# Wavelet, expert-choice and scan kernel: setup loads on two queues, weight2 streamed on four column groups, two remainder buffers

**Profiler page.** How to read it: one execution, slowest core, us unless ns; L and a number is a source line. 1 busy time by engine, 2 the same in 40 slices (tenths; PEclk the granted TensorE clock), 3 DMA queues, 4 the chain that set the end, 5 groups by cost and what they waited for, 6 DMA issues and landing times. The chain is left out here.

```text
span 2242.3 us, 40929 instructions
## 1 busy us (share of the span) xinstructions
PE 2109.8 (94%) x14462; PEld 1619.5 (72%) x14462; DVE 1297.8 (58%) x2619; ACT 1035.8 (46%) x2882; POOL 590.8 (26%) x645
## 2 busy tenths in 40 slices
PE   4999991799999989999999999999996999999999
PEld 2555550477777779999999999999994555555554
DVE  3777778567666653222222222222225999999998
ACT  3666664333333413333344444444445544445551
POOL 3555543222222200000000000000005565656551
PEclk9999995599999999999999999999996999999999
DMA  2955541222222200000000000000003555555543
GB/s 78 242 169 169 166 143 32 71 85 85 95 90 81 95 21 1 0 0 0 3 1 0 0 0 0 0 0 0 0 0 101 131 130 129 130 129 131 131 118 77
DMA packets 176417, 159.06 MB, mean 71 GB/s; under 512 B 25976, under 2 KB 126360, under 8 KB 176280
## 3 DMA queue, kind: packets, MB, share of 16 engines
q1 hardware_dynamic: 175768, 156.91, 25.5%
q0 software_dynamic: 512, 0.53, 0.1%
HBM read 56.72 MB, written 67.11 MB: 55 GB/s over the span
## 5 line engine op out<-in xcount | busy, mean ns | idle before, releaser
L1157 PE MATMUL s_ps<-g_ring,g_T 128*128 128x128 f32 x7620 | 853.8, 274 | 7.0 <-DVE g_ring L1200 7.0
L1157 PEld LDWEIGHTS s_ps<-g_ring,g_T 128*128 128x128 f32 x7620 | 852.9, 191 | 7.7 <-DVE g_ring L1200 7.6
L1189 DVE SCALAR_TENSOR_TENSOR g_ring<-s_ps,s_xs 128x128 f32<-128x128 f32 x508 | 148.5, 292 | 419.6 <-PE s_ps L1157 419.6
L1537 POOL TENSOR_TENSOR g_X<-tm_x,g_X 128x512 f32<-128x512 f32 x64 | 83.5, 1326 | 866.7 <-DVE tm_m L1617 866.7
L1245 ACT ACTIVATE g_X<-g_ring 128x256 f32<-128x256 f32 x254 | 172.3, 678 | 292.8 <-DVE g_ring L1189 292.8
L1626 DVE TENSOR_TENSOR tm_Z<-tm_pg,tm_nd 128x1024 f32<-128x1024 f32 x256 | 299.1, 1210 | 10.0 <-PE tm_pg L1420 9.8
L1432 PE MATMUL tm_po<-tm_Z,g_wexp 128*64 128x512 f32 x1024 | 247.7, 605 | 0.0
L1229 ACT ACTIVATE g_X<-g_ring 64x256 f32 x256 | 106.8, 417 | 205.0 <-DVE g_ring L1189 202.8
L1189 DVE SCALAR_TENSOR_TENSOR g_ring<-s_ps,g_X 128x128 f32<-128x128 f32 x254 | 74.3, 292 | 210.8 <-PE s_ps L1157 210.8
L1240 ACT ACTIVATE s_xs<-g_X 128x256 f32<-128x256 f32 x254 | 161.3, 636 | 0.6 <-PEq L1139 0.6
L1420 PE MATMUL tm_pg<-tm_gT,tm_sel 96*128 96x512 f32 x512 | 147.2, 409 | 0.9 <-DVE tm_Z L1626 0.8
(11 more groups left out here) (275 smaller groups left out, 3146.1 us busy)
## 6 DMA issues: line engine op xcount, KB each, us to landing
tm_nd<-tm_nS SPq DMA_DIRECT2D x256, 128.0 KB, 2.4
g_X<-in_x SPq DMA_DIRECT2D x128, 128.0 KB, 2.9
x1s<-g_X SPq DMA_DIRECT2D x64, 256.0 KB, 2.1
x1tok<-g_X SPq DMA_DIRECT2D x64, 256.0 KB, 2.5
tm_x<-x2s SPq DMA_DIRECT2D x64, 256.0 KB, 2.9
y<-tm_yo SPq DMA_DIRECT2D x128, 128.0 KB, 2.5
g_X<-x1s SPq DMA_DIRECT2D x32, 256.0 KB, 2.8
x2s<-g_X SPq DMA_DIRECT2D x32, 256.0 KB, 2.0
```

Source lines behind the costliest of these rows:

```text
L1157: last = pe.matmul(out, g.T[i][:, d * P:d * P + P], g.ring[(u - 1) % RING][:, images(c), d:d + 64], start=(d == 0), stop=(d == ND - 1))
L1189: dve.scalar_tensor_tensor(g.ring[n % RING][:, images(c), inner], conv, 0.0, x[:, images(c)], ALU.max, ALU.add).then_inc(y_ready[c], 1)
L1537: pool.tensor_tensor(xv, natural(x2[t % 2][i][:]), xv, ALU.add).then_inc(s["x3"], 1)
```

**Starting point.**

| what | value |
| --- | --- |
| time before, median of 3 runs | 2247.61 us (2244.87 to 2248.52) |
| profiled execution, its time | 2244.33 us |
| profiled execution, its span | 2242.3 us |
| PE busy | 2109.8 us, 94% of the span |
| PEld busy | 1619.5 us, 72% |
| DVE, ACT, POOL busy | 1297.8, 1035.8, 590.8 us |
| PE busy in 0 to 20 us | 1.95 us |
| PE busy in 56 to 300 us | 244.00 us |
| PE busy in 370 to 390 us | 0.00 us |
| DVE's last subtraction of the expert choice (L758) | 405.37 to 414.05 us |
| PE's first delta matmuls (L974) | 421.26 to 423.34 us |
| PE busy in 500 to 600 us | 97.42 us |

**Task.**

```python
x = x + L0_conv(_ln_c(x))          # Haar DWT, exp scales, w1/b1, w2/b2, inverse DWT
t = _to_tokens(x)
t = t + L0_ffn(_ln_t(t))           # expert choice: 32 experts, top 8 tokens of each
x = _from_tokens(t, x)
x = x + L1_conv(_ln_c(x))          # four scans (w_ud, w_du, w_lr, w_rl), 9 taps
...
# L0_ffn, for each image of the batch
probs = softmax(logits, axis=1)                       # over the tokens
vals, idx = top_k(probs.transpose(0, 2, 1), 8)
pooled = einsum('bked,bke->bed', gathered, topv)
h = gelu(einsum('ebd,edh->ebh', [pooled, 1], weight1))   # 65 -> 256
out = einsum('ebh,eho->ebo', [h, 1], weight2)            # 257 -> 64
outputs[idx] += out * topv
```

**Change tried.** Setup: SP issues only six weight loads ahead, then the first three chunks of x, and last six loads that the mixer waits for before its first use of b1 on ACT; ACT's queue issues ten small loads. The second expert layer holds the hidden values of 32 columns as PE's weights and streams the 64 columns of an expert's weight2, with four experts in four column groups of the array; the result is copied, turned by eight transposes, and the bias is added by a matmul after it. The scaling writes full 128-partition tiles with masked scales in place of 32-partition blocks over a cleared tile. The first two x1 chunks of the next block are loaded during the expert choice. In the apply stage the remainder of the square has two buffers.

```diff
@@ -164,6 +165,12 @@
...
 
+
+
+def x_chunk(a, c, t):
+
+    src = a["x"].rearrange("b c (j t) w -> b t c j w", t=2)
+    return src[c % B, t][:, c // B * JR:c // B * JR + JR, :]
 
...
@@ -184,30 +191,31 @@
...
         turned, gate_blocks, gate_centred = m.sem("turned"), m.sem("gblk"), m.sem("gcen")
-        rec_ready, rec_turned, exp_ready, chain, done = (
-            m.sem("rec"), m.sem("recT"), m.sem("es"), m.sem("chain"), m.sem("done"))
+        rec_ready, rec_turned, exp_ready, chain, s_loaded = (
+            m.sem("rec"), m.sem("recT"), m.sem("es"), m.sem("chain"), m.sem("sld"))
         g.setup_sems = [loaded, ident_ready, const_ready, turned, gate_blocks, gate_centred, rec_ready, rec_turned,
-                        exp_ready, chain, done]
-        NL = 2 * 8 + 1 + 4 + 1
+                        exp_ready, chain, s_loaded]
+        NL = 2 * 3
+        NS = 2 * 5
         with nc.Block() as block:
...
             def _(sp):
-                def load(dst, src):
-                    sp.dma_start(dst, src, allow_slow_non_contiguous=True).then_inc(loaded, 16)
+                def load(dst, src, sem):
+                    sp.dma_start(dst, src, allow_slow_non_contiguous=True).then_inc(sem, 16)
 
...
                     part = slice(h * C, h * C + C)
-                    load(w1n[:, :, h], a["w1"].rearrange("o (j c) -> o j c", j=4))
-                    load(gwn[:, h], a["gate_w"])
-                    load(w2n[part, :, 0:C], a["w2"].rearrange("(j c) o -> c j o", j=4))
-                    load(w2n[part, :, C:C + 1], a["b2"].rearrange("(j c o) -> c j o", j=4, o=1))
-                    for j, s in enumerate(("s_ll", "s_lh", "s_hl", "s_hh")):
-                        load(s4[part, j:j + 1], a[s].rearrange("(c o) -> c o", o=1))
-                load(g.b1[0:C], a["b1"].rearrange("(c o) -> c o", o=1))
+                    load(w2n[part, :, 0:C], a["w2"].rearrange("(j c) o -> c j o", j=4), loaded)
+                    load(w1n[:, :, h], a["w1"].rearrange("o (j c) -> o j c", j=4), loaded)
+                    load(gwn[:, h], a["gate_w"], loaded)
+                for c in range(AHEAD):
+                    for t in range(2):
+                        sp.dma_start(g.xr[c][t * C:t * C + C].rearrange("p (j w) -> p j w", j=JR),
+                                     x_chunk(a, c, t)).then_inc(g.xin[c], 16)
+                load(g.b1[0:C], a["b1"].rearrange("(c o) -> c o", o=1), g.late_loaded)
                 for q in range(4):
-                    load(g.gate_b[q * E0:q * E0 + E0, :], a["gate_b"].rearrange("(e o) -> e o", o=1))
-                load(g.w2bias, a["weight2"][:, HID:HID + 1, :].rearrange("e h o -> e (h o)"))
-                sp.wait_ge(loaded, 16 * NL)
+                    load(g.gate_b[q * E0:q * E0 + E0, :], a["gate_b"].rearrange("(e o) -> e o", o=1), g.late_loaded)
+                load(g.w2bias, a["weight2"][:, HID:HID + 1, :].rearrange("e h o -> e (h o)"), g.late_loaded)
 
...
@@ -244,9 +252,10 @@
...
                                       g.ident[:, (2 * b2 + 1) * E0:(2 * b2 + 2) * E0], ALU.add)
-                dve.tensor_copy(g.sele[0:E0], bcast(g.ident[0:E0, 0:E0], 2, B))
+                dve.tensor_copy(g.sele[0:E0], bcast(g.ident[0:E0, 0:E0], 1, 4))
                 dve.tensor_tensor(g.Cm[:], g.ident, g.J[:], ALU.subtract).then_inc(const_ready, 1)
                 dve.wait_ge(loaded, 16 * NL)
+                dve.wait_ge(s_loaded, 16 * NS)
 
...
@@ -280,7 +289,14 @@
...
             def _(act):
-                act.wait_ge(loaded, 16 * NL)
+                for h in range(2):
+                    part = slice(h * C, h * C + C)
+                    act.dma_start(w2n[part, :, C:C + 1], a["b2"].rearrange("(j c o) -> c j o", j=4, o=1),
+                                  allow_slow_non_contiguous=True).then_inc(s_loaded, 16)
+                    for j, n in enumerate(("s_ll", "s_lh", "s_hl", "s_hh")):
+                        act.dma_start(s4[part, j:j + 1], a[n].rearrange("(c o) -> c o", o=1),
+                                      allow_slow_non_contiguous=True).then_inc(s_loaded, 16)
+                act.wait_ge(s_loaded, 16 * NS)
                 act.activation(es[:], s4[:], ACT.Exp).then_inc(exp_ready, 1)
...
@@ -342,7 +356,7 @@
...
                         sp.dma_start(buf(c)[t * C:t * C + C].rearrange("p (j w) -> p j w", j=JR),
-                                     x_src[c % B, t][:, c // B * JR:c // B * JR + JR, :]).then_inc(xin[c % XBUFS], 16)
+                                     x_chunk(a, c, t)).then_inc(xin[c % XBUFS], 16)
 
...
@@ -362,8 +376,6 @@
...
 
-                for c in range(AHEAD):
-                    load(c)
                 for sem in g.setup_sems:
...
@@ -474,6 +487,8 @@
...
                 def copy_low(c):
+                    if c == 0:
+                        act.wait_ge(g.late_loaded, 16 * 6)
                     wait(act, s["low"], c + 1)
...
@@ -635,7 +650,7 @@
...
     g.swapm, g.sel64, g.sele, g.hpc, g.thr, g.base = (
-        v.take(P), v.take(2 * E0), v.take(E0, B), v.take(1), v.take(K0), v.take(2))
+        v.take(P), v.take(2 * E0), v.take(4, E0), v.take(1), v.take(K0), v.take(2))
     g.small_at = v.at
...
@@ -659,21 +674,24 @@
...
         mean, var, pooled = v.take(2, K0), v.take(2, K0), v.take(2, C)
-        hT = v.take(2, E0 * B)
+        rzm = v.take(2, 2)
         hid = g.W1[:, 0:ROUNDS, :]
+        hT = g.W1[:, 16:16 + ROUNDS, :].rearrange("p e h -> p (e h)").rearrange(
+            "p (t r x) -> p t r x", t=2, r=ROUNDS)
+        outS = gath.rearrange("p a k c -> p (a k c)")[:, 0:N]
         idx = m.sb("idx", [P, 2, K0], U32)
...
         wn, wf = m.sb("wn", [C, 2, C * TAPS]), m.sb("wf", [P, TAPS, C])
-        psw, psp, pst = (m.ps(n) for n in ("psw", "psp", "pst"))
+        psw, psp, pst, pso = (m.ps(n) for n in ("psw", "psp", "pst", "pso"))
         psh = m.ps("psh", (P, ROUNDS * HID))
...
             m.sem(n) for n in ("mi", "vln", "vexp", "pool", "poolT", "pT", "hid", "hT", "out", "oT", "outT", "dn"))
-        hid_s, hid_t, removed, padded_r, shared, mixed = g.setup_sems[2:8]
+        hid_s, hid_t, removed, padded_r, shared, mixed, scales_r, out_s = g.setup_sems[2:10]
         taps_copied, taps_lo, cleared = m.sem("tcp"), m.sem("tlo"), m.sem("clr")
...
@@ -683,8 +701,11 @@
...
                 load_taps(sp, g, a, 0, wn)
-                for sem in g.scan_sems[1][4:6]:
+                for sem in g.scan_sems[1][4:6] + g.xin[0:B]:
                     sp.sem_clear(sem)
+                sp.wait_ge(hid_r, ROUNDS)
+                for n in range(2):
+                    load_x1(sp, g, n, early_buffer(g, n))
 
...
@@ -752,6 +773,8 @@
...
                                   ).then_inc(removed, 1)
+                link(dve.tensor_scalar(rzm[:, 1], rz, hpc, 1.0 / P, ALU.mult, ALU.mult))
+                dve.tensor_tensor(rzm[:, 0], rz, rzm[:, 1], ALU.subtract).then_inc(scales_r, 1)
                 dve.wait_ge(removed, 2)
...
@@ -788,32 +811,32 @@
...
                                    ACT.Copy).then_inc(hid_s, 1)
-                turned = psh[:].rearrange("p (r t j x) -> p t r j x", r=ROUNDS, t=2, j=GROUPS)
+                turned = psh[:].rearrange("p (r t x) -> p t r x", r=ROUNDS, t=2)
                 act.wait_ge(hid_t, 1)
                 for t in range(2):
-                    last = act.activation(hT[:, t].rearrange("p (r j b) -> p r j b", r=ROUNDS, j=GROUPS),
-                                          turned[:, t, :, :, 0:B], ACT.Gelu)
-                last.then_inc(hT_r, 1)
+                    act.activation(hT[:, t], turned[:, t], ACT.Gelu).then_inc(hT_r, 1)
                 act.wait_ge(out_r, 1)
-                src = psp[0:C, 256:256 + E0 * B].rearrange("p (e a b) -> p a b e", e=E0, a=2)
+                act.activation(outS, pso[:], ACT.Copy).then_inc(out_s, 1)
+                src = psh[0:C, 0:ROUNDS * P].rearrange("c (r j x) -> c r j x", r=ROUNDS, j=GROUPS)[:, :, :, 0:B]
+                act.wait_ge(outT_r, 1)
                 for h in range(2):
-                    last = act.activation(oT[0:C, :, :, h], src, ACT.Copy)
+                    last = act.activation(
+                        oT[0:C, :, :, h].rearrange("c a b (r j) -> c (a b) r j", r=ROUNDS),
+                        src.rearrange("c r j b -> c b r j"), ACT.Copy)
                 last.then_inc(oT_r, 1)
-                act.wait_ge(outT_r, 1)
-                for b in range(B):
-                    p, b2 = divmod(b, 2)
+                act.wait_ge(scales_r, 1)
+                act.wait_ge(outT_r, 2)
+                for p in range(2):
                     for h in range(2):
-                        q = slice((2 * b2 + h) * E0, (2 * b2 + h + 1) * E0)
-                        last = act.activation(g.D[q, p, h * C:h * C + C], pst[q, p * C:p * C + C], ACT.Copy,
-                                              scale=rz[q, p:p + 1])
+                        last = act.activation(g.D[:, p, h * C:h * C + C], pst[:, p * C:p * C + C], ACT.Copy,
```

(65 more changed lines are left out.)

**Forecast.** PE was taken to bound the steady stretches, so only seams counted: setup -10, expert choice -2.4, early loads -0.5, second remainder buffer -1, sum -14, giving 2233.5 us, range 2226 to 2241.

**Effect.** Faster: a run takes 1.5% less time than it did.

| | before | after |
| --- | --- | --- |
| time, median of 4 runs each | 2247.57 us (2244.87 to 2248.52) | 2213.65 us (2211.57 to 2214.93) |
| ratio, 95% interval | | 0.985 (0.9833 to 0.9867) |
| span of the profiled execution | 2242.3 us | 2213.0 us |
| DVE busy | 1297.8 us | 1273.2 us |
| PE busy | 2109.8 us | 2096.7 us |

The account below looks back on a forecast made before the run.

Parts of the forecast that it names:

- the second remainder buffer helps only while the scan's lead-in runs, about 1: First scan: the second buffer for the square's low part saves about 1 us, in the lead-in only.
- steady stretches keep their time: Away from the three seams: PE is busy nearly all the time and keeps its matmuls, so nothing was counted there.
- Setup, forecast -10 us: Kernel start: compute starting earlier saves 6.5 us and x chunks already there another 3.5, together -10 us.
- earlier start of compute: Setup: compute waits for ten issues on ACT's queue, starting at about 9 us instead of 15.58, saving 6.5 us.
- Expert choice, forecast -2.4 us: Expert choice: the weights for the scan, ready at 418.25 + 2.53 before, come about 2.4 us earlier.
- -6.9, +1.7, +0.6, +3.6, +0.4, -1.2: Expert choice, us: second layer -6.9, Gelu +1.7, copy +0.6, eight transposes +3.6, bias matmuls +0.4, four full-height scalings -1.2.
- a pass goes by its weight load, and 32 columns should give about 54 ns: Second expert layer: 32 stationary columns instead of 64 cut a pass from 108 to about 54 ns, 6.9 us in all.
- The eight transposes: Expert choice, after the second layer: eight transposes of its result add 3.6 us.
- The turned-back result and the bias: Expert choice, after the second layer: the bias matmuls add 0.4 us.
- does not hold them: End of expert choice: DVE's subtraction, ended at 414.05 us, does not delay the weights for the scan.
- The early loads: Next block's start: loading its first x1 chunks early frees only 0.5 us before the first addition.
- The way to a slower kernel: Ahead of the scan: less matmul work delays TensorE's full clock by 35 to 40 us, costing up to 20; slower: 0.04.

**Why the prediction's direction was right and its size wrong.**

**The main cause.** Nearly half of the gain, 15.6 us of 33.9, came from the second remainder buffer in the first scan, and it came from a collision that ended, not from PE's waiting for the remainder. The remainder is the low part of the square that POOL subtracts in the apply stage; the split is DVE's subtraction that leaves the low part of a scan line, which the line's last five matmuls read. In nearly one line of four, POOL's subtraction (1.29 us) started 0.19 us ahead of DVE's split; both read two operands from SBUF, and the split then took 1.38 us in place of 0.43. The rest of the gain lay in the setup (9.5 us by the trace) and in the expert choice (6.4 us).

The scan is a chain of PE and DVE, so the matmuls on the split came late: five of them started 1.03 us after the five before them in place of 0.61, and took 0.89 us in place of 0.78. That is 0.53 us each time. The trace has 28 such splits, which makes 15 us; 15.0 us were measured between the first line and the last normalised chunk (359.6 to 344.6 us). The same stretch took 344.4 us where the kernel before had nothing but the second buffer, 359.9 us in the changed kernel with one buffer, 361.2 us with both buffers and POOL held until the split began, and 350.4 us with one buffer and POOL held until the split was over. Of whole executions, all on one chip: put into the kernel before alone, the buffer brought 2242.92 down to 2227.33 us. In the profiled execution of that kernel 15.2 us lay in this stretch; two effects of the clock elsewhere nearly cancelled (2.0 us gained ahead of the apply stage, with 0.83 granted at 400 to 403 us and 0.64 at 403 to 408 in place of 0.50, and 1.6 us lost in the scans after). With both buffers in place and POOL only held until the split began, the changed kernel took 2228.49 us, as with one buffer (2226.99 us). With one buffer and POOL held until the split was over, it took 2219.63 us.

The Trainium skill's page "SBUF — State Buffer", section "Who interferes with whom", says that a DVE instruction with two SBUF inputs contends with a GpSimd instruction that reads SBUF, and that the order of issue decides which of them blocks. The traces here agree: POOL's subtraction, which was first, kept its 1.29 us, the split ended 0.28 us after it, and DVE's multiplication with one operand in PSUM kept its 0.69 us under it.

**The step that failed: "the second remainder buffer helps only while the scan's lead-in runs, about 1".** It measured 15.6 us, and nearly all of it came after the lead-in: the lead-in, from the apply stage's first matmul to the first line, took 24.4 us with the buffer alone in place of 24.6. The prediction asked only whether PE waited for the remainder, and there the trace said no. It never asked why the split's mean was far above its usual time. That was to be seen before the change: 120 splits had a mean of 672 ns, while all 128 had a median of 428 and a longest of 1378, and POOL's 158.1 us of waits for the variance matmul told when POOL would start. PE being 97% busy hid it: PE's waits for the split summed to only 7.5 us and those of its weight loads to 13.3, while PE completed 710 matmuls in 100 us before and 739 after. All splits before, then POOL's waits, then the groups of lines before and after:

```profile
L1057 DVE TENSOR_TENSOR g_yl<-g_X,g_yh x128: 425/428/1378, 446.3 to 825.3; 128x256 fp32r<-128x256 f32 x128
```

```profile
POOL af_sql L1048 <- PE af_dl L994: 158.1, 30, 7.3
```

```profile
L1057 DVE TENSOR_TENSOR g_yl<-g_X,g_yh 128x256 fp32r<-128x256 f32 x120 | 80.6, 672 | 4.2
```

```profile
L1094 DVE TENSOR_TENSOR g_yl<-g_X,g_yh 128x256 fp32r<-128x256 f32 x120 | 54.0, 450 | 4.2
```

**The statement that steady stretches keep their time** failed with it. Their matmuls were the same, as stated, but the order in time of POOL and DVE was not.

**Setup, forecast -10 us: right.** The mixer's first matmul came at 16.86 in place of 26.33 us, 9.5 us. Its parts were 5.6 us for the earlier start of compute, where 6.5 had been forecast (9.98 rather than about 9), and 3.9 for the x chunks that were there, where 3.5 had been. ACT's function table load, which took from 7.41 to 8.69 us, was not what held it: DVE waited for the last of the small loads.

**Expert choice, forecast -2.4 us: too small.** The forecast's own terms (-6.9, +1.7, +0.6, +3.6, +0.4, -1.2) add up to -1.8, not -2.4. The stretch from the first matmul on the pooled tokens to the end of the scalings fell from 30.30 to 22.39 us, 7.9 us; the block's end gained 6.4. Three terms were mis-sized. The layer's passes took 27 ns, not 54. The step "a pass goes by its weight load, and 32 columns should give about 54 ns" halved the 108 ns for half the columns and left out that four column groups may work side by side: a weight load took 169 ns on average while a pass began every 27 ns, where it had been 227 and 108. No run took the groups away, so this rests on the trace. The layer took 4.15 us from first to last in place of 13.81. The Trainium skill's page "TensorEngine Tiling (Array Packing)", section "Key Properties", states that different tiles can run weight loads and matmuls in parallel, and the trace agrees, with four groups at 27 ns a pass. The eight transposes took 1.07 us, not 3.6: sixteen transposes had taken 3.68 us in sixteen passes, so eight had to be counted as eight; they also ran at a granted clock of 1.00 (398 to 400 us), against 0.50 before. The turned-back result and the bias took 2.01 us where the two transposes had taken 0.48, so 1.5 more and not 0.4. The step that DVE's subtraction, the last of the expert choice, "does not hold them" (the weights for the scan) also failed: ACT was done at 403.25, DVE only at 404.70, and the block ended behind DVE. That took back 1.5 us. The early loads, forecast at 0.5, gave just that: the next block's first addition came 0.04 us after its matmuls in place of 0.54.

**The way to a slower kernel did not come.** PE's clock was granted at 0.50 of full speed (1.2 GHz) at 415 to 420 us and at 0.99 (2.4 GHz is full) at 435 to 440, 20 us earlier than before by windows of 5 us, where the work itself came 16 us earlier. The shorter second expert layer put nothing off.

**What stays open.** The medians are 33.9 us apart, the profiled executions 29.3. The two halves measured on one chip make 31.5 us. Which stretch holds the remaining few us is not settled; the highest and the lowest time of one kernel are 1.9 to 6.2 us apart. In the profiled executions, 2.1 of the 31.4 us were lost again: 0.5 before the next scan's first matmul, and 1.6 up to the last stage's. After the change PE was granted 0.83 for 10 us in there (1085.9 to 1095.9 us), and 1.00 at the same place before; 10 us at 0.83 give up 1.7 us, an estimate. With the buffer alone in the kernel before, it was the same: 872.3 us from the next scan's first matmul to the last stage's in place of 870.7, and 0.83 at that place. Why the clock fell there is open.

**What to carry to other kernels.**

Compare the mean, the median and the longest duration of each repeated DVE instruction before believing that a stretch is bound by PE: one that is sometimes three times as long as usual may have a neighbour on POOL, as here. A wait for a buffer on an engine with much idle time can still cost, since it sets when that engine runs and against what; a buffer can end that, and a well placed further wait can give part of it (here 9.5 us of 15.3 in the scan). Where a bottleneck is removed in one chain, look for the second one that ends just behind it: here DVE's subtraction took 1.5 us of 7.9.

**What the runs showed of the hardware that was not expected.**

A DVE subtraction with both operands in SBUF, 0.43 us alone, took 1.38 us under a POOL subtraction that had begun 0.19 us earlier; POOL's own duration did not change (1.29 us against 1.30). A split that began when POOL's subtraction had only 0.24 us to go took 0.53 us. In both cases it ended 0.28 to 0.29 us after POOL's:

```profile
606.56 1.27 POOL L1048 TENSOR_TENSOR af_sql<-g_X,af_sqh 128x512 fp32r<-128x512 f32 x1 [4.12 <-ACT af_sqh L1024]
...
607.59 0.53 DVE L1057 TENSOR_TENSOR g_yl<-g_X,g_yh 128x256 fp32r<-128x256 f32 x1
```

This short overlap is still there after the change (0.53 us at 607.18), which is why the mean split is 450 ns and not 426.

A pass of float32 with 128x32 weights and 64 columns took 27 ns on four column groups and 1.2 GHz for most of it, a quarter of the 108 ns of 128x64 weights with 4 columns.
